# Edge filters of the third message layer made in the first block and scattered with the edge records

## What was changed

The filters of all edges are made in the first block, in the edges' own order, four columns of 128 edges at a time, and scattered in one record with the source fields (8 + 512 floats); 8 more scatters write padding records into the empty slots. Slots by source are computed first, those by destination, the norm and the table of layer 1 between the filters. The reload takes only the first 8 floats of each record; the message stage loads the filters by chunk with plain transfers. Its attribute, hidden and filter work is gone, the loops are unrolled, the partial sums have four buffers in place of two, and the order of DVE's work is new. The count of degrees moves from the first block to the memory layer, whose loop is unrolled as well.

```diff
-RS = 32
+RS = 8
+ROW = RS + D
 RD = 4
-S_RBF, S_U, S_W, S_LO, S_OTHER = 0, 20, 23, 24, 25
+S_U, S_W, S_LO, S_OTHER = 0, 3, 4, 5
...
+QUAD = 4
+GROUPED = EP // QUAD
+FOLDS = 4
+FOLD = EP // FOLDS
+PADS = SLOTS // P - EP
+RINGS = 4
+AT_DST, AT_STATS, AT_TURN, AT_TABLE, AT_MAPS = 2, 7, 10, 19, 28
+COUNTS = EP // NT
+LOG2 = math.log(2.0)
...
+def prepare(nc, c, a, w0):
...
+        ring = [s.sb(f"ring{b}", [P, QUAD, ROW]) for b in range(RINGS)]
+        attr = s.sb("attr", [P, FOLD * P])
...
+        def columns_of(g):
+            j, m = g % 2 * 2, g // 2 * 2
+            return [(j + u) * FOLD + m + v for u in range(2) for v in range(2)]
...
+                sp.dma_start(e.keys[:, 0, :], a["src"].rearrange("(p c) -> p c", p=P)).then_inc(src_in, 16)
+                sp.dma_start(e.offset[:], a["edge_attr_3"].rearrange("(p c) f -> p c f", p=P)).then_inc(edge_in, 16)
+                sp.dma_start(e.weight[:], a["edge_weight"].rearrange("(p c) -> p c", p=P)).then_inc(edge_in, 16)
+                sp.dma_start(e.keys[:, 1, :], a["dst"].rearrange("(p c) -> p c", p=P)).then_inc(edge_in, 16)
+                sp.wait_ge(cleared, 2)
+                sp.dma_start(attr[0:FOLDS * RBF, :], a["edge_attr_20_t"]).then_inc(attr_in, 16)
+                for j in range(FOLDS):
+                    sp.dma_start(wf1[j * RBF:(j + 1) * RBF, j, :], a["L2_gnn_Wf1"]).then_inc(filt_in, 16)
+                    sp.dma_start(wf1[FOLDS * RBF:FOLDS * RBF + 1, j, :], a["L2_gnn_bf1_t"].rearrange("p o -> o p"))\
+                        .then_inc(filt_in, 16)
+                sp.dma_start(wf2[:], a["L2_gnn_Wf2_t"]).then_inc(filt_in, 16)
+                sp.dma_start(bf2[:], a["L2_gnn_bf2_t"].partition_broadcast(P)).then_inc(filt_in, 16)
                 sp.dma_start(c.X[:, :, :], a["x"].rearrange("(t p) d -> p t d", p=P)).then_inc(x_in, 16)
-                sp.wait_ge(cleared, 1)
-                sp.dma_start(c.by_src.rearrange("(p c) f -> p c f", p=P), pad_s[:]).then_inc(padded, 16)
+                sp.dma_start(e.typ[:], a["edge_type_4"].rearrange("(p c) -> p c", p=P)).then_inc(dst_in, 16)
+                sp.dma_start(w0[:], by_rows(a["L0_gnn_weight_t"][0])).then_inc(w0_in, 16)
+                sp.wait_ge(blank, 1)
                 sp.dma_start(c.by_dst.rearrange("(p c) f -> p c f", p=P), pad_d[:]).then_inc(padded, 16)
...
+                sp.wait_ge(pads_landed, 16 * PADS)
+                for b in range(RINGS):
+                    sp.wait_ge(landed[b], 16 * QUAD * len(range(b, GROUPED, RINGS)))
+                sp.dma_start(c.rec_s[:], c.by_src.rearrange("(p c) f -> p c f", p=P)[:, :, 0:RS]).then_inc(reloaded, 16)
+                sp.wait_ge(reloaded, 16)
...
+                for g in range(GROUPED):
+                    for x, k in enumerate(columns_of(g)):
+                        if x == 0:
+                            pool.wait_ge(copied, g + 1)
+                        if x % 2 == 0:
+                            pool.wait_ge(evicted, 2 * g + x // 2 + 1)
+                        pool.indirect_dma_start(c.by_src, bass.IndirectOffsetOnAxis(ap=c.slot[:, 0, k:k + 1], axis=0),
+                                                ring[g % RINGS][:, x, :], None).then_inc(landed[g % RINGS], 16)
+                    if g == 0:
+                        pool.wait_ge(fielded, 6)
+                        pool.wait_ge(placed, 2)
+                        for k in range(PADS):
+                            pool.indirect_dma_start(c.by_src,
+                                                    bass.IndirectOffsetOnAxis(ap=e.pad_slot[:, k:k + 1], axis=0),
+                                                    pad_s[:], None).then_inc(pads_landed, 16)
...
+                def softplus(g):
+                    k = g % 2
+                    act.wait_ge(pre_ok, g + 1)
+                    if g >= 2:
+                        act.wait_ge(hid_ok, g - 1)
+                    act.activation(size[k][:], pre[k][:], ACT.Abs).then_inc(sized, 1)
+                    act.wait_ge(sized, g + 1)
+                    act.activation(size[k][:], size[k][:], ACT.Exp, scale=-1.0).then_inc(raised, 1)
+                    act.wait_ge(raised, g + 1)
+                    act.activation(size[k][:], size[k][:], ACT.Ln, bias=c.ones[:, 0:1]).then_inc(logged, 1)
+                def fields(g):
+                    if g == 0:
+                        act.wait_ge(fielded, 6)
+                        act.wait_ge(united, 1)
+                    if g >= RINGS:
+                        act.wait_ge(landed[g % RINGS], 16 * QUAD * (g // RINGS))
+                    j, m = g % 2 * 2, g // 2 * 2
+                    there = ring[g % RINGS][:, :, 0:RS].rearrange("p (u v) f -> p u v f", u=2)
+                    act.copy(there, loose[:].rearrange("p (j m) f -> p j m f", m=FOLD)[:, j:j + 2, m:m + 2, :])\
+                        .then_inc(copied, 1)
+                softplus(0)
+                softplus(1)
+                for g in range(GROUPED):
+                    fields(g)
+                    if g + 2 < GROUPED:
+                        softplus(g + 2)
...
+                def filters(g):
+                    pe.wait_ge(hid_ok, g + 1)
+                    for u in range(2):
+                        half = 2 * g + u
+                        if half >= 2:
+                            pe.wait_ge(evicted, half - 1)
+                        for v in range(2):
+                            k = 2 * u + v
+                            last = pe.matmul(fps[half % 2][:, v * D:(v + 1) * D], hid[g % 2][:, k * P:(k + 1) * P],
+                                             wf2[:], start=True, stop=True)
+                        last.then_inc(filtered, 1)
...
+                def hidden(g):
+                    dve.wait_ge(logged, g + 1)
+                    if g >= 2:
+                        dve.wait_ge(filtered, 2 * (g - 1))
+                    dve.scalar_tensor_tensor(out=hid[g % 2][:], in0=pre[g % 2][:], scalar=0.0, in1=size[g % 2][:],
+                                             op0=ALU.max, op1=ALU.add).then_inc(hid_ok, 1)
+                def evict(g):
+                    for u in range(2):
+                        half = 2 * g + u
+                        dve.wait_ge(filtered, half + 1)
+                        if u == 0 and g >= RINGS:
+                            dve.wait_ge(landed[g % RINGS], 16 * QUAD * (g // RINGS))
+                        dve.tensor_tensor(ring[g % RINGS][:, 2 * u:2 * u + 2, RS:ROW],
+                                          fps[half % 2][:].rearrange("p (v f) -> p v f", v=2),
+                                          bf2[:].unsqueeze(1).to_broadcast([P, 2, D]), ALU.add).then_inc(evicted, 1)
...
+                hidden(0)
+                for g in range(GROUPED):
+                    if g + 1 < GROUPED:
+                        hidden(g + 1)
+                    evict(g)
+                    if g == 0:
+                        pads()
+                    if g == AT_DST - 1:
+                        count(1)
+                    if g == AT_DST + 1:
+                        place(1)
+                    if g == AT_DST + 2:
+                        dst_fields()
...
+                def count(e):
+                    pe.wait_ge(marked, e + 1)
+                    pe.matmul(degree[:], lows[e % LOWS][:], c.of_tile[:, e, :], start=e == 0, stop=e == EP - 1)\
+                        .then_inc(counted, 1)
...
+                def mark(e):
+                    if e >= LOWS:
+                        dve.wait_ge(counted, e - LOWS + 1)
+                    dve.tensor_scalar(lows[e % LOWS][:], c.iota[:, 0:P], c.loose_d[:, e, D_LO:D_LO + 1], None,
+                                      ALU.is_equal).then_inc(marked, 1)
...
-        attr = [s.sb(f"attr{k}", [P, QUAD, RBF]) for k in range(2)]
-        attr_t = s.sb("attr_t", [RBF, D])
-        size = [s.sb(f"size{b}", [P, D]) for b in range(QUADS)]
-        above = [s.sb(f"above{b}", [P, D]) for b in range(QUADS)]
-        hid = [s.sb(f"hid{b}", [P, D]) for b in range(QUADS)]
...
+        fil = [s.sb(f"fil{b}", [P, QUAD, ROW]) for b in range(BLOCKS)]
...
+                for b in range(CH // QUAD):
+                    if b >= BLOCKS:
+                        sp.wait_ge(summed, QUAD * (b - BLOCKS + 1))
+                    sp.dma_start(fil[b % BLOCKS][:], table[:, b * QUAD:(b + 1) * QUAD, :])\
+                        .then_inc(filed[b % BLOCKS], 16)
+                    if b == BLOCKS - 1:
+                        ahead.start(sp, loaded)
...
+                def gather(q):
+                    if q >= RING:
+                        pool.wait_ge(summed, q - RING + 1)
+                    pool.indirect_dma_start(rows[q % RING][:], None, c.rows[0:N, :],
+                                            bass.IndirectOffsetOnAxis(ap=at[:, q:q + 1], axis=0))\
+                        .then_inc(landed[q % RING][0], 16)
+                def vectors(q):
+                    k = q % MADE
+                    if q >= MADE:
```

(184 more changed lines are left out.)

603 lines of the change are left out of this document (274 added, 329 removed).

## The computation

```python
xs = x[:, :C] @ (W_in2f_s / sqrt(C));  xv = einsum('nci,cf->nfi', x[:, C:].reshape(n, C, 3), W_in2f_v) / sqrt(C)
sj, vj = xs[idx_j], xv[idx_j]                                   # rows gathered for every edge
u = r_ij / norm(r_ij)                                           # edge_attr_3
h = shifted_softplus(f_ij @ Wf1 + bf1)                          # edge_attr_20: 20 -> 128
W = (h @ Wf2 + bf2) * rcut_ij[:, None]                          # the filter, 512 columns are needed
m_s = stack([sj * Y0, einsum('efi,ei->ef', vj, Yv) / sqrt(3)]) * W[:, :2F]
m_v = stack([sj * Yv, vj * Y0]) * W[:, 2F:4F, None]
agg = segment_sum(concatenate([m_s, m_v]), idx_i)               # then small dense products per node
```

## Baseline

| what | value |
|---|---|
| time, median of 3 (range) | 2865.0 us (2863.84 to 2875.72) |
| the profiled execution: its own time; its span | 2868.39 us; 2866.7 us |
| busy: PE, DVE, ACT, Pool | 2194.7, 1780.7, 625.3, 1539.0 us |
| first scatter starts | 67.18 us |
| message stage of layer 3, first to last sum | 1887 to 2401 us |
| memory layer, 645 to 1290 us: transfers | 94% of the DMA engines, 369 GB/s |

### Profiler output for the unedited kernel

One profiled execution on the slowest core, in us unless ns is written; L12 is line 12 of the kernel. 1 busy time (PEld: TensorE's weight loads), 2 busy tenths in 40 slices (PEclk: granted clock), 3 DMA queues, 4 the chain that ended last, 5 costly groups with the idle time before them and its releaser, 6 DMA issues. The chain is left out here.

```text
span 2866.7 us, 28372 instructions
## 1 busy us (share of the span) xinstructions
PE 2194.7 (77%) x5424; PEld 919.0 (32%) x5424; DVE 1780.7 (62%) x4546; ACT 625.3 (22%) x1600; POOL 1539.0 (54%) x1582
## 2 busy tenths in 40 slices
PE   0933888577778787779895784789999998488975
PEld 0631223233333333334331333323333333232332
DVE  6423772577877777522678225379989995537753
ACT  0000001122222222210000201265666554110000
POOL 0776776477777777755776000045555552027730
PEclk9856999799898999989998895889999999799997
DMA  7103672499999999932775000122222220037721
GB/s 108 42 13 126 210 210 66 177 391 399 399 396 380 396 404 400 409 133 78 213 210 171 8 8 16 50 59 72 73 73 71 71 73 26 15 106 209 210 66 48
DMA packets 172071, 471.95 MB, mean 165 GB/s; under 512 B 45611, under 2 KB 51199, under 8 KB 171600
## 3 DMA queue, kind: packets, MB, share of 16 engines
q0 software_dynamic: 128912, 423.34, 42.2%
q1 hardware_dynamic: 43072, 47.70, 5.7%
HBM read 449.00 MB, written 21.94 MB: 164 GB/s over the span
## 5 line engine op out<-in xcount | busy, mean ns | idle before, releaser
L1277 PE MATMUL m_out<-m_rows,m_diag 128*128 128x512 f32 x1024 | 493.7, 636 | 164.7 <-ACT m_diag L1243 164.7
L1298 POOL DMA_INDIRECT m_rows<-in_L_ffn_w_rows,m_memory x512 | 516.1, 1008 | 186.9 <-issue 111.0
L1396 DVE SCALAR_TENSOR_TENSOR m_rows<-XL,m_rows 128x512 f32<-128x512 f32 x512 | 334.8, 688 | 107.3 <-DMA m_rows<-in_L_ffn_w_rows,m_memory 93.3
L1277 PEld LDWEIGHTS m_out<-m_rows,m_diag 128*128 128x128 f32 x1024 | 200.6, 203 | 445.6 <-ACT m_diag L1243 251.6
L1243 ACT ACTIVATE m_diag<-ident,m_value 128x128 f32<-128x128 f32 x512 | 163.6, 390 | 510.8 <-DVE m_value L1403 495.2
L1566 POOL TENSOR_TENSOR t_mess<-t_rows,t_filt 128x384 f32<-128x384 f32 x144 | 149.0, 1034 | 195.9 <-DVE t_filt L1757 195.7
L677 PE MATMUL l0a_part<-l0a_rows,l0a_hot 128*128 128x512 f32 x288 | 155.6, 633 | 117.1 <-DMA l0a_rows<-rows,l0a_at 110.3
L366 POOL DMA_INDIRECT by_src<-l0g_loose_s,slot x136 | 132.8, 976 | 107.9 <-POOLq L65 64.2
L1777 DVE TENSOR_TENSOR tg_total<-tg_total,t_part 128x1024 f32 x144 | 174.6, 1213 | 14.4 <-issue 10.1
L1627 ACT ACTIVATE t_mess<-t_mess,rec_s 128x128 f32<-128x128 f32 x432 | 141.8, 391 | 182.4 <-DVE t_mess L1761 182.4
L366 POOL DMA_INDIRECT by_dst<-loose_d,slot x136 | 132.8, 977 | 75.2 <-issue 40.2
(11 more groups left out here) (378 smaller groups left out, 3188.0 us busy)
## 6 DMA issues: line engine op xcount, KB each, us to landing
m_rows<-in_L_ffn_w_rows,m_memory POOLq DMA_INDIRECT x512, 5.9
rows<-l1t_row SPq DMA_DIRECT2D x32, 256.0 KB, 2.0
l1w_w<-in_L_gnn_W_rel SPq DMA_DIRECT2D x4, 1024.0 KB
l1h_w<-in_L_gnn_W_ffn SPq DMA_DIRECT2D x2, 2048.0 KB, 7.5
by_src<-bin_pad_s SPq DMA_DIRECT2D x1, 2304.0 KB, 14.4
rec_s<-by_src SPq DMA_DIRECT2D x1, 2304.0 KB, 8.5
l0a_rows<-rows,l0a_at POOLq DMA_INDIRECT x144, 3.7
l1a_rows<-rows,l1a_at POOLq DMA_INDIRECT x144, 3.7
```

The lines of the kernel that those rows point to most:

```text
L1277: pe.matmul(out[u][:], diag[slot][:], rows[slot][:, D:2 * D], start=h == 0 and k == 0, stop=h == HEADS - 1 and k == TOPK - 1).then_inc(use ...
L1298: pool.indirect_dma_start(rows[slot][:], None, a["L0_ffn_w_rows"], bass.IndirectOffsetOnAxis(ap=memory[T % 2][:, h * TOPK + k:h * TOPK + k ...
L1396: last = dve.scalar_tensor_tensor(out=rows[first + k][:, 0:D], in0=c.XL[:, bass.ds(T, 1), :] .rearrange("p a d -> p (a d)"), scalar=1.0, i ...
```

## On the chip

New time over old: 1.0964, so slower.

The changed kernel takes 3145.64 us (median of 4, 3142.17 to 3148.03) against 2867.2 us before: the ratio is 1.0964, 95% interval 1.0949 to 1.098. The prediction was 2838 us.

The account below looks back on a forecast made before the run. The prediction took a ring of DVE and PE to bound the message loop and Pool's scatters the first block. Its sum was 2865 - 10 - 18 - 5 + 5 = 2837; it predicted 2838 us, between 2785 and 2925.

Parts of the forecast that it names:

- The ring: Third layer's message loop: add waits for PE's sum, sum for outer, outer stands behind add; 3.5 us a lap, gain 10.
- the easy sum: Message loop: DVE's work counted alone would need some 2.7 us per chunk.
- the signals: Message loop: signals between engines add about 0.1 us to each lap.
- the lap's term for DVE's last product: Message loop: DVE's last product of a chunk (outer) takes 0.27 us of each lap.
- The strongest way to slower: Message loop: PE works about half the time, half clock doubles its passes, 248 us more, about 3085; one in seven.
- The time ahead of the loop: Stretch before the message loop: the first hidden blocks go, an estimated 18 of 57 us gained.
- The first block: Start of kernel, ending near 252 us: Pool's scatters set the pace, start near 35 instead of 67; 5 us gained.
- fit under Pool: First block: PE's 4.3 us per four columns stays below Pool's 5.2.
- the 5 that were allowed: First block: the strided reload of short fields costs about 5 us more.
- The memory layer: Memory stage, bound by transfers: the degree count adds PE and DVE work, 5 us lost.
- The range: Whole kernel: measured time between 2785 and 2925 us, around 2838.
- the chances: Whole kernel: faster by over 0.5% 0.60, within 0.5% 0.17, slower 0.23.

## Looking back

### Why the prediction was wrong

**What slowed the kernel.** The main cause is the order of DVE's work in the third layer's message loop. DVE adds the sum of chunk q-1 before it makes the last product of chunk q; the add waits for PE's sum of q-1, and that waits for the last product of q-1. PE and DVE therefore take turns in a ring, one lap per chunk, and the loop went from 514 to 806 us. With only that product moved ahead of the add, the loop took 447 us and the kernel 2783.44 us, against 3145.64 for the change and 2867.2 before. The ring alone doesn't cost much, though: it is expensive because of what happens inside it at every lap. DVE's last product meets a product of Pool and takes 1.15 us in place of 0.28, and PE, which pauses longer for it, loses clock. With only that meeting taken away the loop took 532 us. So the loss needs both, and either one undone ends it.

**The ring was foreseen, and its bare price nearly right.** The prediction refused the easy sum (2.7 us per chunk from DVE's own work), found the ring and forecast a lap of 3.5 us: DVE's last product 0.27, PE's four passes 1.98, the add 1.21, and small terms. With Pool's gathers 3 chunks ahead instead of 6, which leaves the ring and takes only the meeting out, the lap was 3.67 us: 0.43 from the start of the last product to PE's passes, 2.10 to the add, 1.14 to the next product. Put at about 0.1, the signals and the start of the passes came to 0.27. Even so, those 0.17 us in 144 laps are about the whole gain that was forecast: the kernel with the bare ring took 2872.43 us, 1.0004 of the time before, and not 2838.

**The step that failed: the lap's term for DVE's last product, 0.27 us.** The duration was read from the kernel before, where that product takes its filter from PSUM (0.27 to 0.29 us in all 144 chunks) and where Pool's product had ended 0.33 us before it started (2154.19 and 2154.52). The change puts the filter into SBUF, and the product meets Pool's. In the changed kernel the end of a sum releases both DVE's add and Pool's gather; the gather (0.98 us) and the add (1.22 us, 1.14 to the next start) are nearly as long as each other, so Pool's product of three vectors and DVE's last product start together (both at 2201.75) in chunk after chunk, and the DVE product takes 1.15 us in place of 0.28 (its time in the ring without the meeting). The Trainium skill has this in its page "SBUF — State Buffer", section "SBUF: two separate sides": a VectorE operation with two SBUF inputs and a GpSimd operation that reads SBUF exclude each other. By that rule, the traces agree: the product with two SBUF operands went from 0.28 to 1.15 us beside Pool's product, while the add, which takes one operand from PSUM, kept its 1.22 us beside the same Pool product. The trace of the kernel before already showed it, in lines that the prediction didn't use:

```profile
2152.99 0.34 DVE L1751 SCALAR_TENSOR_TENSOR t_along<-t_rows,rec_s,t_along 128x128 f32<-128x128 f32 x1
2153.16 1.03 POOL L1566 TENSOR_TENSOR t_mess<-t_rows,t_filt 128x384 f32<-128x384 f32 x1 [1.55 <-DVE t_filt L1757]
2153.25 0.42 DVE L1761 TENSOR_TENSOR t_mess<-t_fps,t_rows 128x256 f32<-128x256 f32 x1
2153.58 0.76 DVE L1751 SCALAR_TENSOR_TENSOR t_along<-t_rows,rec_s,t_along 128x128 f32<-128x128 f32 x1
```

The same DVE operation on SBUF operands (L1751) takes 0.34 us when it starts ahead of Pool's product and 0.76 us when it starts inside it, and ends 0.15 us after it, as the last product does in the changed kernel; the product with its filter in PSUM (t_fps, L1761) takes 0.42 us beside Pool, as in every chunk (0.41 to 0.42).

With the clock held at 1.00 by two unused products on PE per lap and the meeting left in, the loop took 648 us. The meeting alone is thus worth 648 - 532 = 116 us.

**The risk that was named, and under-rated: the clock.** The strongest way to slower was put at one in seven: a low clock at 248 us more, about 3085. It came, but by way of the stretch, the longer last product. In the ring without the stretch PE paused 1.72 us per lap and was granted 0.99 in the loop; by itself the ring did not bring the low clock. The stretch lengthened the pause to 2.58 us, and the clock fell to 0.71, a mix of the two levels of 2.4 and 1.2 GHz. That a longer lap on DVE's side is enough, without Pool's part in it, was shown by a memset of 0.89 us on DVE, put into the ring without the stretch: the clock fell from 0.99 to 0.60 and the kernel went from 2872.43 to 3227.15 us. In the changed kernel the low clock is worth 806 - 648 = 158 us, since the two unused products left the rest of the lap as it was (the last product still took 1.15 us, and PE still waited for it).

The loop's 292 us are then 18 for the bare ring (532 against 514), 116 for the meeting, and 158 for the clock, which the meeting caused. Taking the meeting away gave back both, 274 us, with one constant, the lead of the gathers. The 18 are against the old loop: with DVE's last product moved ahead of the add as well, the loop took 387 us and the kernel 2723.72, so the bare ring held back 145 us of what the change had freed.

**The time ahead of the loop**, where the first hidden blocks were made, was forecast at 18 us gained. The first sum now comes 10.9 us after DVE's clearing of the total starts, not 30.0: 19 us.

**The first block** was forecast 5 us shorter and became 12.5 longer. Its scatter started at 40.8 us, not near 35. From first to last scatter it took 209.2 us against 175.5 before, 34 more where the prediction allowed 22 (10 for the pads, 12 for DVE's binning and norm between the evictions). What went beyond came mostly from PE and not from DVE: from 160 to 212 us PE was busy all 52 us, since eight groups of four columns carry layer 1's table products as well (3.60 us each), and a group took 7.73 us. Pool's longest waits for filters lie there, six of 2.9 us, so PE didn't fit under Pool in that stretch as the prediction had it. Reading the short fields out of long records took 13.8 us from issue to first use against 9.3, the 5 that were allowed. **The memory layer** was forecast at 5 lost for the degree count and the stretch that holds it, with the first layer's aggregation ahead, came out 3.6 shorter; why isn't shown. In the six experiments, alike up to the third message layer, layer 1's first gather started at 264.2 to 268.8 us, against 255.1 before, and the stretch after it was 6 to 13 us shorter than before: both terms came out the other way than forecast, and the loss in the first block is clear of what the same code varies by.

**The range** (2785 to 2925) held the ring at full clock, 2872.43, and the chances followed the sum, with 0.23 on slower. Neither held the case that two engines released by one event would meet at every lap.

### What to carry to other kernels

When work leaves a pipelined loop, draw the waits of one iteration as a ring with program order as an edge, and ask of every instruction in it which operations of other engines the same event releases: they can meet at every lap, and a duration from a trace where they didn't meet, or where an operand lay in PSUM and not in SBUF, is not good there. Put what feeds another engine ahead of what waits for that engine. And where PE is in such a ring, price its pause too: a delay of 0.9 us on another engine cost 2.5 us per lap here, because PE's clock fell.

### What the runs showed of the hardware

- In the loops of the ring the granted clock fell steeply as PE's pause grew: it was 1.00 with a pause of 0.86 us between products, 0.99 with 1.72, 0.71 with 2.58 and 0.60 with 2.71. PE's busy share hardly differed, 53% of the loop at 0.99 and 55% at 0.71, as slow passes count longer (0.59 us each at full clock, 1.06 at the low one). The pause and the work done per time change together in these runs, so which of them the clock follows stays open.
- Extra products without any use made the kernel 153 us faster in the ring with the meeting; in the ring without it, at 0.99, one such product changed nothing (2867.85 us against 2872.43).
- A Pool gather (an indirect transfer, 0.98 us) beside a product with two SBUF operands doesn't lengthen it (0.28 us); Pool's arithmetic of 1.00 us does (1.15 us).
